# Cross-attention queries of the first four pairs spread on TensorE, the score bound reduced by a product, context loads reordered in the load queue

## What was changed

Half 0's cross queries: pairs 0 to 3 are spread by the one-hot matrices on TensorE and copied by ScalarE, and only pairs 4 to 7 go by the store and the loads back; the wait for these loads moves from `check_bound` to the first group of the second four pairs. The one-hot matrix of the queries gets a place of its own in the tile `wT`, since it lives longer. The maximum of the bound over the partitions is a product that turns the column into a row and a reduction of VectorE on one partition, in place of GpSimd's all-reduce. SyncE issues the context's chunks 4 to 6 in front of the store and the loads of half 1's self-attention parts, where it issued them behind. The blocks of half 1's maxima begin at slot 36, not 44, and the phase has 73 slots, not 77. GpSimd cuts the cross queries before it finishes the last chunk's keys.

```diff
@@ -48,15 +48,15 @@
 PRE, PRE_UNITS = 4, 32
 
 
-SLOTS, HALF_GAP = 77, 12
-REDUCED_AT, TURNED_AT, OUT_AT = {16: 0, 32: 1, 60: 2}, {18: 0, 34: 1, 62: 2}, {40: 0, 56: 1}
+SLOTS, HALF_GAP = 73, 4
+REDUCED_AT, TURNED_AT, OUT_AT = {16: 0, 32: 1, 52: 2}, {18: 0, 34: 1, 54: 2}, {40: 0, 56: 1}
 
 
 SPREAD_PAIRS = 4
-HALF_STEPS = dict(back0=56, back1=57, attn_t=59, project=61, norm_t=64, query=66, norms=69)
-
-
-LATE_STEPS = dict(back0=8, back1=11, attn_t=14, project=17, norm_t=24, query=27, norms=32)
+HALF_STEPS = dict(back0=56, back1=57, attn_t=59, project=61, norm_t=64, query=66, norms=69, flag=71)
+
+
+LATE_STEPS = dict(back0=8, back1=11, attn_t=14, project=17, norm_t=24, query=27, norms=32, flag=36)
 WEIGHTS_BEHIND = (188, 192, 196)
 UNITS = NP
 BLK = 32
@@ -181,7 +181,8 @@
         cfull = YB[:, 0]
         csq = YB[:, 1, 0].bitcast(bf16).rearrange("p (b n) -> p b n", b=2)
         crem = YB[:, 1, 1]
-        spread = prf.bitcast(bf16)[:, 0:2, :].rearrange("p u n -> p (u n)")[:, 0:6 * SPREAD_PAIRS * P].rearrange("p (w m a n) -> p w m a n", w=2, m=3, n=P)
+        spread = [t.bitcast(bf16)[:, 0:3 * SPREAD_PAIRS * P].rearrange("p (m a n) -> p m a n", m=3, n=P)
+                  for t in (prf[:, 0:2, :].rearrange("p u n -> p (u n)"), wT[:].rearrange("p t i -> p (t i)"))]
         kx_tile = KX[:, 0].rearrange("p a n -> p (a n)")[:, 0:NP * P].rearrange("p (a n) -> p a n", n=P)
         FB = QQ[:].rearrange("p h a n -> p (h a n)")[:, 0:6 * S].bitcast(f32).rearrange("p (t n) -> p t n", t=3)
         wb = wraw[:].rearrange("p t (b i) -> p (t b) i", i=BLK)
@@ -194,7 +195,7 @@
             lat_ready lat_copied_act lat_copied_dve q_ready q_hi q_rem q_mid key_hi key_rem key_mid
             vs_ready vs_copied m_scores m_reduced neg_parts
             neg_rows self_ready self_exp self_pv self_out xq_ready xq_hi xq_rem xq_mid xq_lo xsq x_norm xq_stored
-            bound_col bound_all flag_ready xs_ready x_exp x_pv x_closed x_out v_scores v_bits v_step v_exp v_pv
+            bound_col bound_row flag_ready xs_ready x_exp x_pv x_closed x_out v_scores v_bits v_step v_exp v_pv
             am_col am_all up_ready up_copied gate_ready gate_copied gate_q sig_raw sig_done
             oq_ready y_ready y_done out_stored""".split()
         s = {n: sem(n) for n in names}
@@ -425,7 +426,7 @@
                 return 2 * h + (name in ("back1", "project"))
             if h:
                 return 6
-            return 4 if name in ("back1", "project", "query") else 3
+            return 4 if name in ("back1", "project", "query", "flag") else 3
 
         def slow_done(qb):
 
@@ -479,6 +480,8 @@
 
             store_parts(0)
             spread_parts(0, slice(SPREAD_PAIRS, NP))
+            for c in range(4, 7):
+                load_chunk(c)
             store_parts(1)
             spread_parts(1, slice(0, NP))
             sp.wait_ge(s["lines_stored"], 32)
@@ -503,10 +506,8 @@
                 sp.wait_ge(s["xq_lo"], h + 1)
                 sp.dma_start(q_dram[1].rearrange("i p n -> p i n")[:, :, halves[h]], part[:, :, halves[h]]).then_inc(s["xq_stored"], 16)
                 sp.wait_ge(s["xq_stored"], 16 * h + 16)
-                fill_queries(sp, 1, xq_spread[h], h)
-
-            for c in range(4, 7):
-                load_chunk(c)
+                fill_queries(sp, 1, xq_spread[h], h, slice(0 if h else SPREAD_PAIRS, NP))
+
             shift_rows(0)
             for c in range(7, 10):
                 load_chunk(c)
@@ -587,7 +588,8 @@
             step(pool.memset(zeros[:], 0.0))
             step(pool.memset(ones[:], 1.0))
             pool.memset(nhalf[:], -0.5)
-            step(pool.memset(spread, 0.0))
+            pool.memset(spread[0], 0.0)
+            step(pool.memset(spread[1], 0.0))
             step(pool.memset(cmask[:, 0:HALF - P], 0.0))
             pool.memset(VC[:, 0:KT - 1, :, 1, :], 0.0)
             pool.memset(VC[:, 0:KT - 1, :, 0:3:2, 8:9], 1.0)
@@ -601,7 +603,7 @@
             pool.wait_ge(s["q_mid"], 2)
             pool.tensor_tensor(part[:, 2, HALF:S], qrem[1], part[:, 1, HALF:S], ALU.subtract).then_inc(q_lo[1], 1)
 
-            def chunk(c):
+            def chunk_parts(c):
 
                 b, n = c % 2, chunk_rows(c)
                 pool.wait_ge(s["k_full"], c + 1)
@@ -612,6 +614,10 @@
                 if c >= 2:
                     pool.wait_ge(s["n_ready"], c - 1)
                 pool.tensor_tensor(csq[:, b, 0:n], cpart[:, b, 0, 0:n], cpart[:, b, 0, 0:n], ALU.mult).then_inc(s["k_sq"], 1)
+
+            def chunk_stored(c):
+
+                b, n = c % 2, chunk_rows(c)
                 pool.wait_ge(s["k_mid"], c + 1)
                 pool.tensor_tensor(cpart[:, b, 2, 0:n], crem[:, 0:n], cpart[:, b, 1, 0:n], ALU.subtract).then_inc(s["k_lo"], 1)
                 pool.wait_ge(s["k_lo"], c + 1)
@@ -634,14 +640,14 @@
                 pool.tensor_tensor(kpart[:, 0, halves[h]], part[:, 0, halves[h]], part[:, 0, halves[h]], ALU.mult).then_inc(s["xsq"], 1)
                 pool.wait_ge(s["xq_mid"], h + 1)
                 pool.tensor_tensor(part[:, 2, halves[h]], rem[:, halves[h]], part[:, 1, halves[h]], ALU.subtract).then_inc(s["xq_lo"], 1)
-                pool.wait_ge(s["bound_col"], h + 1)
-                pool.partition_all_reduce(col[:, 2 + h:3 + h], col[:, h:h + 1], P, ABSMAX).then_inc(s["bound_all"], 1)
 
             for c in range(NCH):
-                chunk(c)
+                chunk_parts(c)
+                chunk_stored(c)
             root(1, 0)
-            chunk(NCH)
+            chunk_parts(NCH)
             cross_half(0)
+            chunk_stored(NCH)
             root(1, 1)
             cross_half(1)
             for h in range(2):
@@ -812,6 +818,9 @@
                     query_mid(0)
                 if 0 <= unit_behind(d) < PRE_UNITS:
                     self_unit(unit_behind(d))
+            for p in range(SPREAD_PAIRS):
+                act.wait_ge(s["spread_queries"], SPREAD_PAIRS + p + 1)
+                act.activation(QQ[:, 0, p, :], ps[:, 5 + p % 3, :], ACT.Copy).then_inc(s["queries_copied"], 1)
 
             for n, (g, k) in enumerate(XU):
                 ring = act_before(g)
@@ -898,7 +907,7 @@
             dve.wait_ge(s["pool_step"], 4)
             for w, parts in enumerate((KPART, QPART)):
                 for j in range(6):
-                    dst = spread[:, w, parts[j]].rearrange("p a (s r) -> p s a r", s=2)[:, :, :, DK * j:DK * j + DK]
+                    dst = spread[w][:, parts[j]].rearrange("p a (s r) -> p s a r", s=2)[:, :, :, DK * j:DK * j + DK]
                     last = dve.tensor_copy(dst, ident[:].rearrange("p (s d a) -> p s a d", s=2, a=NP)[:, :, 0:SPREAD_PAIRS, :])
             last.then_inc(s["spread_ready"], 1)
             dve.wait_ge(s["lat_ready"], 1)
@@ -976,8 +985,9 @@
 
             def bound_flag(h):
 
-                dve.wait_ge(s["bound_all"], h + 1)
-                step(dve.tensor_scalar(col[:, 16 + h:17 + h], col[:, 2 + h:3 + h], -1.0 if force_exact else (SAFE / NATURAL) ** 2, None, ALU.is_gt))
+                dve.wait_ge(s["bound_row"], h + 1)
+                step(dve.reduce_max(col[0:1, 2 + h:3 + h], ps[0:1, half_bank(0, h, "flag"), 0:P], AX.X))
+                step(dve.tensor_scalar(col[0:1, 16 + h:17 + h], col[0:1, 2 + h:3 + h], -1.0 if force_exact else (SAFE / NATURAL) ** 2, None, ALU.is_gt))
                 dve.tensor_copy(flag[:, h:h + 1], col[0:1, 16 + h:17 + h]).then_inc(s["flag_ready"], 1)
 
             def set_slice(x_):
@@ -1408,7 +1418,7 @@
                 else:
                     pe.wait_ge(s["keys_copied"], p)
                 for m in range(3):
-                    last = mm(ps[:, 4, :], spread[:, 0, m, p, :], kpart[:, m, halves[0]], start=m == 0, stop=m == 2)
+                    last = mm(ps[:, 4, :], spread[0][:, m, p, :], kpart[:, m, halves[0]], start=m == 0, stop=m == 2)
                 last.then_inc(s["spread_keys"], 1)
                 if p == 0:
                     pe.wait_ge(s["lat_copied_act"], 1)
@@ -1416,7 +1426,7 @@
                 else:
                     pe.wait_ge(s["queries_copied"], p)
                 for m in range(3):
-                    last = mm(ps[:, 7, :], spread[:, 1, m, p, :], part[:, m, halves[0]], start=m == 0, stop=m == 2)
+                    last = mm(ps[:, 7, :], spread[1][:, m, p, :], part[:, m, halves[0]], start=m == 0, stop=m == 2)
                 last.then_inc(s["spread_queries"], 1)
 
             pe.wait_ge(s["pool_step"], 2)
@@ -1570,6 +1580,9 @@
                     cross_query(h)
                 if at == steps["norms"]:
                     query_norms(h)
+                if at == steps["flag"]:
+                    pe.wait_ge(s["bound_col"], h + 1)
+                    mm(ps[0:1, half_bank(0, h, "flag"), 0:P], col[:, h:h + 1], ident[:], start=True, stop=True).then_inc(s["bound_row"], 1)
 
             pe.wait_ge(s["identb_ready"], 1)
             spread_pair(0)
@@ -1633,16 +1646,28 @@
 
             def check_bound(qb):
 
-                pe.wait_ge(xq_spread[qb], 192)
```

(25 more changed lines are left out.)

## The computation

```python
x = x + attn(layernorm(x), W_dq, W_uq, W_dkv, W_uk, W_uv, W_o)       # causal, 16 heads x 8
x = x + xattn(layernorm(x), ctx, ctx, Wq, Wk, Wv, Wo)                 # 1024 queries, 6404 keys
x = x + ffn(layernorm(x), w_gate, w_up, w_down)                       # 128 -> 384 -> 128, quantised

# xattn
q = einsum('btd,dnh->btnh', query_input, Wq) * depth ** -0.5
k, v = einsum(ctx, Wk), einsum(ctx, Wv)
weights = softmax(einsum('btnh,bfnh->bnft', k, q), axis=-1)
out = einsum('bfnh,nhd->bfd', einsum('bnft,btnh->bfnh', weights, v), Wo)
```

## Where the time went without the edit

| | |
|---|---|
| time, median of 3 runs | 1029.59 us (1023.2 to 1030.54) |
| the profiled execution: its time, its span | 1030.63 us, 1028.8 us |
| TensorE (PE) busy | 907.6 us, 88% |
| ScalarE (ACT) busy | 836.2 us, 81% |
| VectorE (DVE) busy | 624.1 us, 61% |
| GpSimd (POOL) busy | 84.9 us, 8% |

### One profiled run, no edit

The page is one execution under the profiler, slowest core; times in us unless marked ns, Lnnn a source line. Parts: engine busy times, 40 slices in busy tenths (PEclk is TensorE's granted clock), DMA queues, the critical chain, the costliest instruction groups (busy, mean ns, idle before and its releaser), DMA issues.

```text
span 1028.8 us, 16211 instructions
## 1 busy us (share of the span) xinstructions
PE 907.6 (88%) x6278; PEld 229.7 (22%) x6289; DVE 624.1 (61%) x1057; ACT 836.2 (81%) x969; POOL 84.9 (8%) x102
## 2 busy tenths in 40 slices
PE   7858884799999999999999989999999999998613
PEld 3423341111111122221121211211211111222302
DVE  6633386122222400024999965999992899998497
ACT  4524740699999999999999989999999999997140
POOL 4612552000000000010000000000000000000100
PEclk8955995799999999999999999999999999999766
DMA  4630512001001000003110110110110110110000
GB/s 107 156 100 24 146 47 54 14 24 36 24 25 35 20 25 1 1 24 70 36 35 25 32 28 21 36 35 25 36 32 24 36 31 17 35 32 1 0 0 21
DMA packets 54171, 37.78 MB, mean 37 GB/s; under 512 B 10428, under 2 KB 52864, under 8 KB 54080
## 3 DMA queue, kind: packets, MB, share of 16 engines
q1 hardware_dynamic: 51384, 31.60, 12.3%
q0 software_dynamic: 1632, 4.92, 1.8%
q10 hardware_dynamic: 1072, 0.15, 0.1%
HBM read 28.71 MB, written 7.87 MB: 36 GB/s over the span
## 4 chain that ended last, share of the span: by engine, by line
ACT 51%; issue 20%; PE 17%; DVE 6%; SPq 3%; DMA 2%; POOL 1%; POOLq 0%; another core or an unknown queue 0%; DVEq 0%
ACT PR L827 47%; PE ps L1488 5%; PE ps L1680 2%; SPq L225 2%; ACT PR L825 2%; PE ps L1465 2%; PE ps L1468 1%; ACT PR L786 1%; PE ps L1363 1%; DVE col L1214 1%; PE ps L1372 1%; PE ps L1445 1%; PE ps L1760 1%; DMA self_k_parts<-kpart 1%; SPq L216 1%
## 5 line engine op out<-in xcount | busy, mean ns | idle before, releaser
L827 ACT ACTIVATE PR<-ps 128x1024 f32<-128x1024 f32 x758 | 696.9, 1256 | 30.1 <-PE ps L1680 30.0
L1488 PE MATMUL ps<-PR,VC 128*18 128x512 f32 x3032 | 401.7, 602 | 0.9 <-ACT PR L827 0.8
L1680 PE MATMUL ps<-QQ,KX 50*128 50x512 bf16 x1516 | 276.8, 387 | 31.4 <-issue 17.5
L1680 PEld LDWEIGHTS ps<-QQ,KX 50*128 50x128 bf16 x1516 | 69.2, 93 | 412.8 <-ACT PR L827 370.7
L1025 DVE CUSTOM_DVE_ANT_0 ps<-ps,cmask 128x512 f32<-128x512 f32 (+3 forms) x128 | 60.8, 513 | 93.4 <-PE ps L1445 93.3
L1027 DVE TENSOR_REDUCE mx<-ps 128x1 f32<-128x512 f32 x64 | 42.7, 687 | 70.5 <-PE ps L1445 70.4
L1488 PEld LDWEIGHTS ps<-PR,VC 128*18 128x18 f32 x3032 | 50.9, 96 | 116.7 <-issue 99.9
L1445 PE MATMUL ps<-KS,QQ 48*128 48x512 bf16 (+1 forms) x192 | 55.1, 376 | 11.1 <-DVE mhigh L1025 3.6
L628 POOL TENSOR_SCALAR veps<-moments 128x4 f32<-128x4 f32 x4 | 1.0, 252 | 765.7 <-DVE moments L870 765.7
L1143 DVE TENSOR_SCALAR C<-ps 128x512 int32<-128x512 f32 x56 | 38.5, 687 | 34.7 <-PE ps L1697 34.7
L825 ACT ACTIVATE PR<-ps 128x1024 f32<-128x1024 f32 (+3 forms) x64 | 49.9, 977 | 4.5 <-PE ps L1468 4.5
(11 more groups left out here) (184 smaller groups left out, 804.7 us busy)
## 6 DMA issues: line engine op xcount, KB each, us to landing
KX<-ctx_k_parts SPq DMA_DIRECT2D x128, 72.0 KB
KX<-ctx_k_parts SPq DMA_DIRECT2D x128, 48.0 KB
ctx_k_parts<-cpart POOLq DMA_DIRECT2D x24, 192.0 KB, 3.1
C<-in_ctx SPq DMA_DIRECT2D x12, 256.0 KB, 3.1
KX<-ctx_k_parts SPq DMA_DIRECT2D x128, 24.0 KB
QQ<-q_parts SPq DMA_DIRECT2D x36, 64.0 KB
q_parts<-part SPq DMA_DIRECT2D x4, 384.0 KB, 2.7
self_k_parts<-kpart SPq DMA_DIRECT2D x4, 192.0 KB, 3.3
```

The lines of the kernel that those rows point to most:

```text
L827: act.activation(PR[:, at, :, :], ps[:, b:b + 2, :], ACT.Exp, bias=BIAS0, scale=NATURAL).then_inc(s["x_exp"], 1)
L1488: last = mm(ps[32 * c:32 * c + 18, bank, lo:HALF], window, rows[c // 2][:, c % 2, lo:HALF], start=start and e == 0, stop=bool(stop and e = ...
L1680: last = mm(ps[:, b + a, :], KX[head_rows(a), j % 3, 2 * e + k, at:at + P], QQ[head_rows(a), qb, 4 * hb + 2 * e + k, :], start=True, stop= ...
```

## On the chip

The edit saved 2.5% of the run time.

The kernel after takes 1002.76 us (median of 4 runs, 1000.23 to 1006.65) where the kernel before takes 1029.55 (median of 4, 1023.2 to 1030.54): a ratio of 0.9754, 95% interval 0.971 to 0.9799, so 26.8 us faster. The profiled execution took 1001.3 us, its span 999.5.

The account below looks back on a forecast made before the run. It took the long phase as bound by ScalarE and TensorE, so only its start could move: -6 - 7 + 5 - 11.5 = -19.5 us, giving 1010 us, range 998 to 1021.

Parts of the forecast that it names:

- the end of the first phase: From the cross queries' product to the first scores: 16 us expected in place of 27.6, a gain of 11.5.
- the load order: Context loads: chunk 4 sent earlier is there in time, putting the first self-attention unit about 6 us earlier, not 9.6.
- the clock: Behind the wait for chunk 4: without the idle stretch the granted clock should mostly stay up, 7 us back.
- the added blocks: Eight blocks of maxima brought forward into slots 36 to 43, ahead of the cross queries' product, cost some 5 us.
- the long phase: Bound by ScalarE and TensorE and left as it is; the gain must come from its start, 186.4 us in.
- the check stays: End of the first phase: check and branch, 5 us behind the landing of the queries, remain after the change.
- The all-reduce: End of the first phase: removing it alone would give nothing, but it would bind once the loads are gone.
- The way to no change: First unit waits equally long for shift rows, clock falls, added blocks run at half clock: 1026 us; within 1% 0.12.

## Review

### Why the prediction was right, and where its terms were wrong

The prediction said 1010 us; measured were 1002.76. The main cause is the one it gave most weight, the end of the first phase: 14.5 of the 29.3 us between the two profiled executions, about 9 of them by the spreading on TensorE. Its sum of -19.5 us fell short of -26.8 for reasons of which most can be named. It had the load order at -6 (4.4 us gained), the clock and the added blocks together at -2 (5.5 gained, cause open), the end of the first phase at -11.5 (14.5 gained) and the long phase at nothing (4.7 gained). The last of these gains was luck: it hangs on where a branch falls in the program.

**The end of the first phase.** It was said that four spreads on TensorE in place of store, loads and landing would shorten 27.6 us, from the cross queries' product to the first scores, to 16. (Its own terms, 7.6 to the low part, 4.5 for the spreads and 5 for the check, make 17.) It took 13.2, a gain of 14.5 us. With all pairs spread by store and loads again, and the wait for the queries back in front of the branch, the first scores came 19.7 us behind the low part of the queries, against 7.8; the kernel then took 1015.57 us. Of these 11.8 us, 9.2 are the spreading (the last query was there 15.2 us behind the low part, against 5.9) and 2.6 the wait's place. The low part itself ends 5.3 us behind the product, where it ended 7.6 behind; this goes with GpSimd's new order, which no run undid alone. The spreads and their copies took 5.9 us, not 4.5.

The mis-sized step was "the check stays" with its 5 us. After the copies only 1.9 us remained in front of the first scores, because the wait for the data now stands behind the branch and TensorE's sequencer reads the flag and branches while the spreading matmuls and copies still run: it read the flag from 157.2 us on, the branch lasted from 158.1 to 161.8, and the last copy ended at 160.1. This comes to 3.1 us, the miss of the term. The branch itself was as slow as before (3.7 us, 3.8 before), and it, not the copies, still ends last in front of the first scores.

**The all-reduce.** It was said that its removal would give nothing alone but that it would bind once the loads were gone. With the all-reduce put back the first scores came 3.3 us later, and 2.9 us more were lost behind it, since GpSimd took up its next work 7.1 us behind the all-reduce's record. That kernel took 1009.66 us. So it does bind, as was said; no price had been given. That its removal alone gives nothing was not run; in the kernel before it ended 8.7 us ahead of the loads.

**The load order.** It was said that the first self-attention unit would come 6 us earlier. It came 4.4 us earlier, and with the order alone undone 3.5 later. The reason given, that SyncE then comes later to the lines and shift rows, was right: it issued the shift rows 4.3 us after VectorE had made them, where before it issued them at once, and TensorE waited for them in place of chunk 4, for 2.2 us where it had waited 9.6 (timeline of the kernel after):

```profile
60.63 2.50 SPq L233 DMA_DIRECT2D QQ<-nT  x4
...
65.97 0.61 PE L1475 MATMUL ps<-QQ,KS 50*128 50x512 bf16 x2 [2.23 <-DMA QQ<-nT]
```

The way to no change that was named, a wait for the shift rows as long as that for chunk 4, so did not come about.

**The clock.** It was said that without the idle stretch at chunk 4 the clock would mostly stay up, worth 7 us. This step failed. With no such idle time the granted clock fell to 0.50 all the same and stayed there for 24 us, by the clock records of the trace; with the wait put back it stayed there for 27 us. In the profiled execution of the kernel before it stayed there for 48 us; with 30 idle instructions added at the start, which leave a wait for chunk 4 of 4.6 us in place, for 34. So the length of that stretch isn't set by the wait for chunk 4 alone. What makes the clock fall there, and return sooner or later, stays open; one profile of each kernel can't settle it. Of the 5.5 us between the first unit and the product, which the profiles show as gained, no part of the change could be shown to be the cause: from unit to product it took 87.5 us before and 81.9 after, but 83.8 with the 30 idle instructions alone, and up to 85.6 in a kernel that has the whole change.

**The blocks brought forward.** It was said that they would cost 5 us in front of the product. With the blocks put back to their old slots the product came only 0.7 us earlier, less than the 3 us by which it varies among kernels that run the same up to there, and the first scores 5.6 us later (1008.59 us). Moving them was needed for the rest: the spreads would otherwise have stood 7.5 us behind the low part, waiting for the last block.

**What was not seen.** The long phase was called unchanged, and it lost 4.7 us. Before, TensorE stood 3.0 us at the second call of `check_bound`, and the clock was at 0.50 for 3.4 us behind it. The cause is no part of what the change is about: it moved that branch by 33 instructions in TensorE's program. The trace has each branch as a record of its own (ns: shortest, median, longest of the two). The kernel before, the kernel after, the kernel before with 30 idle instructions added at the start, and the kernel after with 100 instructions added that are only jumped over:

```profile
L1639 PEldq COMPARE_BRANCH  x2: 3507/3662/3818, 182.5 to 601.1; - x2
```

```profile
L1651 PEldq COMPARE_BRANCH  x2: 443/2090/3737, 158.1 to 575.9; - x2
```

```profile
L1641 PEldq COMPARE_BRANCH  x2: 362/394/427, 177.7 to 592.1; - x2
```

```profile
L1651 PEldq COMPARE_BRANCH  x2: 3240/3462/3684, 161.3 to 578.1; - x2
```

Both were slow before; after the change the first was slow (3.74 us) and the second quick (0.44). With 30 idle instructions both were quick, and the kernel before got 7.6 us faster; with the 100 that are never run both were slow, and TensorE stood 3.3 us at the second again.

The page gives the queue that brings instructions (packets, MB, share):

```profile
q8 instruction: 53, 0.87, 0.4%
```

That is 16.4 KB a packet. In the kernel before one packet falls into the middle of the stand, which lasted from 601.6 to 604.6 us (DMA view of 601 to 602.5 us, 40 slices of 0.04 us; the 9 is the packet, at 602.2):

```profile
DMA  0000000000000000000000000000000009000000
```

In the kernel after the packet comes at 573.5 us, 2.4 us ahead of the branch, and nothing waits.

So where the branch and its target fall against the instruction packets decides. This agrees with the Trainium skill, "Runtime: NRT & Kernel Launch", section "Instruction fetch mechanics", which says that a taken branch whose target lies outside the blocks at hand forces a fetch of the target's block before the engine goes on. That section gives no price for it; the stand here was 3.0 and 3.3 us.

The parts do not add up to the whole, since each was undone alone: the spreading, the blocks and the bound's product open the same end of the phase, and each holds it up when it alone is missing.

### What to carry to other kernels

Where a phase ends in store, reload and landing, a product with a one-hot matrix can take their place at a fraction of the time (5.9 us in place of 15 here), but look at everything else that ends near by, as maxima or an all-reduce will bind next. Put waits for data behind a branch and not in front of it, so that reading the flag and fetching instructions runs beside the last work (1.9 us remained here, 4.5 to 5.0 with the wait in front). The other way to the same end is the branch's place: with the wait still in front, 30 idle instructions brought 5.0 down to 1.6 us. In the kernel after the first branch is still slow; moving it was not tried. When a kernel with a jump gets some us faster or slower far from the edit, look at the branch's own record, the idle time behind it and the instruction packets, and move the code by some idle instructions to test it.

### What the runs showed of the hardware that was not expected

- The same branch of TensorE took 3.2 to 3.8 us or 0.36 to 0.50 us, by its place in the program and nothing between: nine slow and seven quick in the eight profiled kernels. In each slow one an instruction packet started 0.4 to 1.5 us behind the branch's start, and the branch ended 2.3 to 2.8 us later. 30 idle instructions turned two slow ones quick and made the kernel before 7.6 us faster (1025.26 to 1017.69 us).
- An all-reduce over 128 partitions of one column put its result into SBUF about 6 us after its input was there (record at 159.91, 5.97 us of idle time in front), but GpSimd's next instruction came only 7.1 us behind it.
- The granted clock fell to 0.50 at 51 to 55 us with and without an idle TensorE in front, and the stretch at 0.50 was 24 to 48 us long over the profiled kernels.
